# A transformer layer on one core: the feed-forward norm in other slots, and another order at the start

## The chip, the core and the metric

The kernel runs on one core of a Trainium2 chip. The core has a matrix engine (TensorE, PE in the profile), a vector engine (VectorE, DVE), an activation engine (ScalarE, ACT), a general one (GpSimd, POOL) and a sequencer that issues most transfers (SyncE, SP); ScalarE can issue transfers too. Sixteen DMA engines carry them. The metric is device time in microseconds (us); smaller is better. Engines wait for each other through semaphores, and each runs its instructions strictly in the order in which they were written.

## The reference, cut to what matters

Two residual branches over 4096 tokens of width 512: windowed attention with rotary positions, and a feed-forward part whose three weights are rounded to -1, 0, 1 times the mean of their absolute values.

```python
def ternary_quant(w):
    scale = jnp.mean(jnp.abs(w)) + EPS
    return jnp.clip(jnp.round(w / scale), -1.0, 1.0) * scale
...
x = x + _layernorm(attention(_layernorm(x), W_qkv, W_out, b_out))   # 16 heads of 32, window 128
x = x + _layernorm(ffn(_layernorm(x), W_up, W_gate, W_down))        # silu(up) * gate, width 2048
```

## The kernel before, in words

The 4096 tokens are eight tiles of 512, and each tile is worked in 32 slots (one slot for a pair of heads and 128 queries: `UNITS`). Slot s is slot u = s mod 32 of tile i = s div 32. Every engine has its own loop over all slots, and what an engine does in a slot, and in which order, is written by hand; nothing is scheduled at run time. In a slot TensorE turns the probabilities of the slot before (up to slot 58; later the DMA does), computes the scores of the slot after next, does some pieces of the filler (Q, K, V of the next head groups, the turned x, the output projection Y), the weighted values of three slots back, and from slot 58 on (`FF_FIRST`) the feed-forward part: `up` in even slots, `gate` in odd ones, and `down`. The feed-forward part goes by halves of 256 tokens, each 16 slots long; `ff_first_slot(half)` is the half's first slot.

Up and gate share one PSUM bank while attention runs. The next `up` waits for `hidden` (VectorE, line 1286), which multiplies the gate product by the other factor and so empties the bank. That factor comes from a tanh on ScalarE (`gate_curve`, line 1035) and `gated` on VectorE (line 1278).

Ahead of a half its tokens go through a layer norm: statistics on VectorE (`ff_statistics`, line 1265; it waits for `x1_done`, the residual on GpSimd, line 841), four small operations on GpSimd (`rstd_of_half`), the norm and an f16 copy on ScalarE (`ff_layer_norm`, line 1021, and `ff_high`, line 1029), the rest in f16 on VectorE (`ff_low`), and a transposing DMA on SP (`turn_hidden_input`, line 585), one for each of the two blocks t of 128 tokens.

The start works on tile 0 alone: x is loaded, normed and turned (`T`), Q, K and V of the first head groups are filled, and the largest absolute value of W gives a power of two that scales them (`w_scale`). Q and K are rotated on VectorE and split into two f16 parts; both go to DRAM (`spill`) and come back in another layout by four transfers each (`Qp`, `Kp`: packs). The first score waits for all eight packs, and so does the first score of every later head group.

Meanwhile the 3 x 8 pieces of the feed-forward weights (0.5 MB each) are loaded twice: once for the sums of absolute values (`load_for_sum` on a queue, `absolute_sum` on ScalarE, line 1065; four buffers, so load m waits for sum m - 4), and once for the rounding (`load_for_cut`, then `to_whole` on GpSimd and `sign` on ScalarE). `sum_slot(m)` and `cut_slot(c)` say in which slot. SP's queue holds all these loads, the spills, packs, carries and turns in one order, and an instruction that waits holds back all behind it.

Of the kernel before, what the change touches and what calls it, by code (L numbers as in the profile page):

```python
# [7 lines left out]
P = 128  # L8
# [54 lines left out]
SUM_FIRST = 2  # L63
# [5 lines left out]
U16 = mybir.dt.uint16  # L69
ROUNDER = 1.5 * 2.0 ** 23  # L70
# [218 lines left out]
def layer(nc, x, w_qkv, w_out, b_out, w_up, w_gate, w_down, cos_t, sin_t, bands, ident_in, out):  # L289
    with ExitStack() as ctx:  # L290
# [138 lines left out]
        x_pow = sem("x_pow")  # L429
        tables_scaled, last_lo_done = sem("tables_scaled"), sem("last_lo_done")  # L430
# [24 lines left out]
        def x_turned(engine, tile):  # L455

            engine.wait_ge(xnT_done, TT * min(tile + 1, T_BY_DMA))
# [21 lines left out]
        def emptied(engine, job):  # L479
# [8 lines left out]
            elif kind == "T":  # L488
                at_least(engine, xnT_done, tile * TT + idx + 1)
# [13 lines left out]
        def sum_slot(m):  # L503

            return SUM_FIRST + (m - AHEAD) * 8 // 5

        def sums_at(s):
            return [m for m in range(AHEAD, 3 * PIECES) if sum_slot(m) == s]
# [26 lines left out]
        def load_for_sum(engine, m):  # L535
# [6 lines left out]
            engine.dma_start(where, weights(n, k * PIECE)).then_inc(sum_loaded[m % 4], 16)  # L542

# [7 lines left out]
        def _(sp):  # L551
# [56 lines left out]
            def pack_q(i, g):  # L608
# [3 lines left out]
                for row, part in enumerate((0, 0, 1, 1)):  # L612
                    sp.dma_start(Qp[row * HD:(row + 1) * HD, g % 2],
                                 spill[0, part].rearrange("(h d) t -> d h t", h=4)).then_inc(q_packed, 16)
# [7 lines left out]
            def pack_k(i, g):  # L622
# [4 lines left out]
                for row, part in enumerate((0, 1, 0, 1)):  # L627
                    sp.dma_start(Kp[row * HD:(row + 1) * HD, g % 2],
                                 spill[1, part].rearrange("(h d) t -> d h t", h=4)).then_inc(k_packed, 16)
# [43 lines left out]
            pack_q(0, 0)  # L673
            pack_k(0, 0)
            for m in range(AHEAD, 3 * PIECES):
                if sum_slot(m) - 4 < 0:
                    load_for_sum(sp, m)
            for t in range(TT):
                load_x(1, t)
            spill_q(0, 1)  # L680
# [3 lines left out]
            sp.dma_start(bias_bc[:], b_out.rearrange("(a n) -> a n", a=1).to_broadcast([P, D])).then_inc(bias_in, 16)  # L684
# [965 lines left out]
```

## Time and profile before

| | |
|---|---|
| median of 3 runs | 1354.56 us (1353.01 to 1355.32) |
| the profiled run, its own time | 1355.11 us |
| its span, first to last instruction | 1352.9 us |
| TensorE busy | 1289.4 us, 95% |
| VectorE busy | 933.2 us, 69% |
| ScalarE busy | 799.1 us, 59% |
| GpSimd busy | 706.4 us, 52% |
| HBM read, written | 84.48 MB, 25.17 MB |

The shares are means over a long middle part, in which TensorE is nearly always busy, and a start and an end, in which it is not. Which engine is waited for has to be read stretch by stretch.

### The profile page before, as it was taken

How to read it: one execution, taken by the hardware profiler on the slowest of the kernel's cores; microseconds unless marked ns; L12 is line 12 of the kernel's file. 1: busy time of each engine (PE TensorE's matmuls, PEld its weight loads, DVE VectorE, ACT ScalarE, POOL GpSimd, SP SyncE). 2: the span in 40 equal slices, each digit the busy share in tenths (PEclk: the TensorE clock that was granted, in tenths of full speed). 3: DMA queues.
4: the chain of work that ended last, by engine and by line, in shares of the span. 5: the costliest groups of instructions: out<-in, count | busy, mean ns of one | idle time of the engine just before them, and what ended most of it. 6: DMA issues, size and time to landing. Idle time of an engine off the chain costs nothing. (4 is left out here: it accounts for less than half of the span.)

```text
span 1352.9 us, 28150 instructions
## 1 busy us (share of the span) xinstructions
PE 1289.4 (95%) x9902; PEld 903.4 (67%) x9902; DVE 933.2 (69%) x2417; ACT 799.1 (59%) x1470; POOL 706.4 (52%) x957
## 2 busy tenths in 40 slices
PE   6697989999999999999999999999999999999997
PEld 3475765766676676766677676766767667666775
DVE  5587877776778766886678767886777767734333
ACT  3598877656556664656556556665656556623332
POOL 2454796645465456545466355555566454516432
PEclk9899999999999999999999999999999999999999
DMA  6797867765678466884677756775767746620100
GB/s 242 238 287 224 240 191 168 151 143 108 136 162 181 103 150 139 159 166 99 149 152 160 142 127 138 157 169 108 152 120 156 146 98 118 123 40 24 30 11 31
DMA packets 397275, 190.73 MB, mean 141 GB/s; under 512 B 318800, under 2 KB 372432, under 8 KB 397136
## 3 DMA queue, kind: packets, MB, share of 16 engines
q1 hardware_dynamic: 396560, 186.85, 61.5%
q10 hardware_dynamic: 576, 2.10, 0.4%
q8 instruction: 79, 1.29, 0.4%
q14 instruction: 60, 0.49, 0.1%
HBM read 84.48 MB, written 25.17 MB: 81 GB/s over the span
## 5 line engine op out<-in xcount | busy, mean ns | idle before, releaser
L1567 PE MATMUL Y<-down_q,room 128*128 128x512 fp8e4 x1024 | 262.2, 379 | 0.6 <-DVE room L1292 0.6
L1491 PE MATMUL J<-xnT,W 128*128 128x512 f32 x512 | 248.1, 611 | 2.4 <-ACT xnT L944 1.6
L982 ACT ACTIVATE prob<-prob,peak 128x256 f32<-128x256 f32 x512 | 230.7, 500 | 14.4 <-DVE peak L1224 14.3
L1224 DVE CUSTOM_DVE_ANT_0 prob<-S,band,neg_score_scale 128x256 f32<-128x256 f32 x512 | 225.8, 479 | 19.3 <-PE S L1431 12.9
L1550 PE MATMUL J<-xT,up_q 128*128 128x256 f16 x1776 | 212.1, 273 | 9.7 <-DVE room L1286 9.7
L1550 PE MATMUL J<-xT,gate_q 128*128 128x256 f16 x1760 | 210.3, 273 | 6.7 <-DVE room L1278 6.7
L1550 PEld LDWEIGHTS J<-xT,up_q 128*128 128x128 fp8e4 x1776 | 172.9, 98 | 55.1 <-DVE room L1286 14.1
L1550 PEld LDWEIGHTS J<-xT,gate_q 128*128 128x128 fp8e4 x1760 | 170.9, 98 | 53.3 <-DVE room L1278 13.7
L833 POOL TENSOR_TENSOR o_n<-o_raw,rinv 128x128 f32<-128x128 f32 x128 | 52.4, 410 | 277.1 <-DVE rinv L1253 277.1
L1035 ACT ACTIVATE room<-J,sig_scale 128x512 f32<-128x512 f32 x111 | 76.2, 687 | 190.8 <-PE J L1550 190.7
L845 POOL TENSOR_TENSOR room<-room 128x512 f16<-128x512 f32 x127 | 147.8, 1164 | 72.3 <-ACT room L1041 72.2
L1041 ACT ACTIVATE room<-room 128x512 f16<-128x512 f32 x128 | 80.2, 627 | 156.4 <-DVE room L1286 155.8
L1278 DVE SCALAR_TENSOR_TENSOR room<-room,J 128x512 f32<-128x512 f32 x111 | 76.3, 687 | 136.9 <-ACT room L1035 136.3
L1239 DVE SCALAR_TENSOR_TENSOR parts<-prob,parts 128x512 f16<-128x512 f32 x198 | 163.8, 827 | 1.9 <-ACT parts L998 1.4
L1466 PEld LDWEIGHTS O<-Vp,turned 128*128 128x128 f16 x1792 | 89.7, 98 | 92.8 <-issue 79.0
L799 POOL TENSOR_TENSOR swp<-swp,sinT 128x512 f32<-128x512 f32 x62 | 96.4, 1555 | 89.9 <-DVE swp L1161 89.9
L1491 PEld LDWEIGHTS J<-xnT,W 128*128 128x128 f32 x512 | 90.7, 196 | 73.6 <-issue 69.2
L1286 DVE SCALAR_TENSOR_TENSOR room<-J,room 128x512 f32<-128x512 f32 x110 | 76.0, 691 | 86.3 <-issue 60.7
L1567 PEld LDWEIGHTS Y<-down_q,room 128*128 128x128 f16 x1024 | 86.3, 97 | 67.7 <-issue 5.6
L1482 PE MATMUL J<-W,xnT 128*128 128x128 f32 x1024 | 129.2, 278 | 0.0
L824 POOL TENSOR_TENSOR split<-rot,split 128x512 f16<-128x512 f32 x64 | 78.0, 1220 | 96.5 <-ACT split L976 89.5
L998 ACT ACTIVATE parts<-prob 128x512 f16<-128x512 f32 x198 | 122.7, 620 | 8.9 <-DMA turned<-parts 8.7
(150 smaller groups left out, 2051.3 us busy)
## 6 DMA issues: line engine op xcount, KB each, us to landing
spill<-split SPq DMA_DIRECT2D x64, 256.0 KB, 2.6
Qp<-spill SPq DMA_DIRECT2D x128, 128.0 KB, 3.0
Kp<-spill SPq DMA_DIRECT2D x128, 128.0 KB, 3.1
x_in<-in_x SPq DMA_DIRECT2D x32, 256.0 KB, 3.4
X<-in_x SPq DMA_DIRECT2D x32, 256.0 KB, 3.1
out_x<-X SPq DMA_DIRECT2D x32, 256.0 KB, 3.0
room<-in_w_gate SPq DMA_DIRECT2D x12, 512.0 KB, 6.3
room<-in_w_down SPq DMA_DIRECT2D x10, 512.0 KB, 5.5
```

The costliest lines, as they stand in the source:

```text
L799: pool.tensor_tensor(swp[:], swp[:], sinT[:], ALU.mult).then_inc(sin_done, 1)
L845: pool.tensor_tensor(h[:, q % HELD, 1, :], hid[:, q % 2, :], h[:, q % HELD, 0, :], ALU.subtract).then_inc(h_lo_done, 1)
L982: e = nc.scalar.activation(prob[:, prob_home(U), a, :], prob[:, prob_home(U), a, :], ACT.Exp, bias=peak[:, prob_home(U), a:a + 1], scale=-1.0)
L998: nc.scalar.activation(parts[:, U % PARTS, 0, :], prob[:, prob_home(U)].rearrange("p h k -> p (h k)"), ACT.Copy, scale=P_SCALE).then_inc(p ...
L1041: nc.scalar.activation(h[:, q % HELD, 0, :], hid[:, q % 2, :], ACT.Copy).then_inc(h_hi_done, 1)
L1224: e = nc.vector.tensor_tensor_reduce(out=prob[:, prob_home(U), a, :], in0=S_ps[U % 2][:, a * 2 * P:(a + 1) * 2 * P], in1=mask[:], scale=ne ...
L1239: nc.vector.scalar_tensor_tensor(parts[:, U % PARTS, 1, :], prob[:, prob_home(U)].rearrange("p h k -> p (h k)"), P_SCALE, parts[:, U % PAR ...
L1466: e = pe.matmul(dst, turned[:, U % TURNED, 4 * part + 2 * a + key_tile, :], v, start=(n == 0), stop=(n == 3))
L1482: e = pe.matmul(dst[:, t * P:(t + 1) * P], xnT[:, c, t * P:(t + 1) * P], W[:, 2, c, g * P:(g + 1) * P], start=(c == 0), stop=(c == DC - 1))
L1491: e = pe.matmul(dst[:], W[:, part, c, g * P:(g + 1) * P], xnT[:, c, :], start=(c == 0), stop=(c == DC - 1))
L1550: e = pe.matmul(dst[:, a * HT * P:(a + 1) * HT * P], w[:, k, c * P:(c + 1) * P], xT[:, half % 2, :, part * DC + k, :], start=(k == 0 and p ...
L1567: e = pe.matmul(Y_ps[t][:], h[:, q % HELD, part, (a * HT + t) * P:(a * HT + t + 1) * P], down_q[:, 2 * pair + a, :], start=(pair == 0 and ...
```

## The change

It does six things. Ones fill a tile at once and TensorE multiplies them by themselves 14 times at first, and 0, 4, 2 and 3 times between the turns of x. The first layer norm goes in two halves, and VectorE, not ScalarE, copies the first two turned blocks. The first Q and K are rotated by tables that are not yet scaled, ahead of the scales, and the scale comes in when they are split, whose second part VectorE makes. Packs of the first group are issued by SP and ScalarE; x of tile 1, bias and Wo are loaded earlier, x of tile 2 later. Sums and their loads have other slots (two of the first four sums now lie in slots 0 and 1), and no weights are loaded between slots 24 and 27. Q and K of tile 1 are filled in three slots, 21 to 23. And the feed-forward layer norm has other slots, for every half.

```diff
-SUM_FIRST = 2
+WARM_UP = [14, 0, 4, 2, 3]
...
-    [("Q", 0, (0, 1))],
-    [("Q", 0, (2, 3))],
-    [("K", 0, (0, 1))],
+    [("Q", 0, (0, 1, 2))],
+    [("Q", 0, (3,)), ("K", 0, (0, 1))],
     [("K", 0, (2, 3))],
+    [],
...
         def sum_slot(m):
-            return SUM_FIRST + (m - AHEAD) * 8 // 5
+            if m < PIECES:
+                return (-2, -1, 0, 1, 2, 4, 5, 6)[m]
+            return PIECES + (m - PIECES) * 3 // 2 + (2 if m >= 3 * PIECES - 2 else 0)
+
+        def load_slot(m):
+            s = sum_slot(m - AHEAD) + 1
+            return -1 if m < AHEAD + 2 else 28 if 24 <= s < 28 else s
...
         def cut_slot(c):
-            return CUT_FIRST + 2 * c if c < CUT_SLOWLY else CUT_FIRST + 2 * CUT_SLOWLY + (c - CUT_SLOWLY) * 2 // 3
+            if c < CUT_SLOWLY:
+                return CUT_FIRST + 2 * c + (1 if c >= CUT_SLOWLY - 2 else 0)
+            return CUT_FIRST + 2 * CUT_SLOWLY + (c - CUT_SLOWLY) * 2 // 3
...
-                for m in range(AHEAD, 3 * PIECES):
-                    if s == sum_slot(m) - 4:
-                        load_for_sum(sp, m)
                 for m in range(3 * PIECES):
-                    if s == cut_slot(2 * m) - 3:
+                    if s == (28 if 24 <= cut_slot(2 * m) - 3 < 28 else cut_slot(2 * m) - 3):
                         load_for_cut(m)
...
-                        if s == ff_first_slot(half) - 6 + 3 * t:
+                        if s == ff_first_slot(half) - 5 + 2 * t:
                             turn_hidden_input(half * HT + t)
-                if 22 <= u < 22 + TT and i + 2 < NM:
-                    load_x(i + 2, u - 22)
+                first_load = 22 if i else 27
+                if first_load <= u < first_load + TT and i + 2 < NM:
+                    load_x(i + 2, u - first_load)
...
-                    if s == first - 9:
+                    if s == first - 8:
                         rstd_of_half(half)
...
-                nc.scalar.activation(split[:, a, 0], rot[:, a, :], ACT.Copy).then_inc(r_hi_done, 1)
+                if n == 0:
+                    nc.scalar.activation(split[:, a, 0], rot[:, a, :], ACT.Identity, scale=w_scale[:]).then_inc(r_hi_done, 1)
...
-                        if s == first - 8 + 2 * t:
+                        if s == first - 6 + 2 * t:
                             ff_layer_norm(half * HT + t)
-                        if s == first - 8 + 4 * t:
+                        if s == first - 6 + 2 * t:
                             ff_high(half * HT + t)
...
+            for t in range(2):
+                job = ("T", t, 0)
+                dve.wait_ge(job_full, NUMBER[job] + 1)
+                nc.vector.tensor_copy(xnT[:, :, t * P:(t + 1) * P],
+                                      J_ps[BANK[NUMBER[job]]][:].rearrange("p (c q) -> p c q", c=DC)).then_inc(first_xnT, 1)
...
-                        if s == first - 13 + 3 * t:
+                        if s == first - 11 + 2 * t:
                             ff_statistics(half * HT + t)
-                        if s == first - 8 + 4 * t:
+                        if s == first - 6 + 2 * t:
                             ff_low(half * HT + t)
...
+            def keep_busy(count):
+                for _ in range(count):
+                    pe.matmul(O_ps[:, 0:P], ones, ones, start=True, stop=True)
```

What this moves on the engines is seen in the order of their instructions, at three places. A row is a line of the code, an operation, what it writes and reads, and how often it stands in a row.

On VectorE at the start, from the maxima over W (`wmax`) to V's split, before (`p_bits` to `neg_score_scale` are the scales):

```order
L1342 TENSOR_REDUCE wmax<-wmax_parts 128x1
L1344 TENSOR_SCALAR p_bits<-wmax_all 128x1
...
L1354 TENSOR_SCALAR neg_score_scale<-p_sq 128x1
L1359 TENSOR_SCALAR cosT<-cosT,w_scale 128x512
L1360 TENSOR_SCALAR sinT<-sinT,w_scale 128x512
L1160 TENSOR_TENSOR rot<-J,cosT 128x512
L1161 STREAM_SHUFFLE swp<-J 128x512
```

and now:

```order
L1394 TENSOR_REDUCE wmax<-wmax_parts 128x1
L1206 TENSOR_TENSOR rot<-J,cosT 128x512
L1207 STREAM_SHUFFLE swp<-J 128x512
L1210 TENSOR_TENSOR swp<-swp,sinT 128x512
L1213 TENSOR_TENSOR rot<-rot,swp 128x512
L1397 TENSOR_SCALAR p_bits<-wmax_all 128x1
...
L1407 TENSOR_SCALAR neg_score_scale<-p_sq 128x1
L1206 TENSOR_TENSOR rot<-J,cosT 128x512
...
L1414 SCALAR_TENSOR_TENSOR split<-rot,w_scale,split 128x512 x2
```

The rotation of Q stands ahead of the scales now, that of K right behind them, and the second parts of both follow on VectorE.

On SP's queue at the start, from the first spills to the first carry, before (`room<-in_w_up` are loads for the sums, `x_in` is x of tile 1):

```order
L606 DMA spill<-split 128x2x512
L620 DMA spill<-split 128x2x512
L613 DMA Qp<-spill 32x4x512 x4
L628 DMA Kp<-spill 32x4x512 x4
L542 DMA room<-in_w_up 128x1024 x2
L555 DMA x_in<-in_x 128x512 x4
L606 DMA spill<-split 128x2x512
L620 DMA spill<-split 128x2x512
L613 DMA Qp<-spill 32x4x512 x4
L628 DMA Kp<-spill 32x4x512 x4
L684 DMA bias_bc<-in_b_out 128x512
L685 DMA Wo<-in_w_out 128x4x512
```

and now:

```order
L560 DMA Qp<-spill 32x4x512 x3
L565 DMA Kp<-spill 32x4x512
L579 DMA x_in<-in_x 128x512 x4
L556 DMA room<-in_w_up 128x1024 x2
L705 DMA bias_bc<-in_b_out 128x512
L706 DMA Wo<-in_w_out 128x4x512
L630 DMA spill<-split 128x2x512
L643 DMA spill<-split 128x2x512
L560 DMA Qp<-spill 32x4x512 x4
L565 DMA Kp<-spill 32x4x512 x4
L556 DMA room<-in_w_up 128x1024 x2
L655 DMA Kc<-Kp 128x4x128
```

Bias and Wo stand ahead of the second round of spills and packs, and the loads for sums 6 and 7 right behind it; the other four packs of the first round are on ScalarE's queue.

On VectorE in slots 77 to 79 (slots 13 to 15 of tile 2), from the second half of the probabilities (`parts`) in slot 77, before:

```order
L1239 SCALAR_TENSOR_TENSOR parts<-prob,parts 128x512
L1324 BN_STATS st_z<-y 128x6
L1326 BN_AGGR mv_z<-st_z 128x2
L1265 BN_STATS st_f<-X 128x6
L1267 BN_AGGR mv_f<-st_f 128x2
L1286 SCALAR_TENSOR_TENSOR room<-J,room 128x512
```

and now, in slot 79:

```order
L1222 TENSOR_TENSOR Vp<-J,Vp 128x16x32
L1285 SCALAR_TENSOR_TENSOR parts<-prob,parts 128x512
L1311 BN_STATS st_f<-X 128x6
L1313 BN_AGGR mv_f<-st_f 128x2
L1332 SCALAR_TENSOR_TENSOR room<-J,room 128x512
```

The statistics of the feed-forward norm (`st_f`, `mv_f`) stand two slots later, again ahead of `hidden`.

## Rows read from the trace of the kernel before

**Rows 1.** The page, part 2: tenths of TensorE's time busy, its granted clock, 40 slices.
```profile
PE   6697989999999999999999999999999999999997
PEclk9899999999999999999999999999999999999999
```

**Rows 2.** Waits of TensorE: us in total, times, the longest.
```profile
PE O L1466 <- DVE o_raw L1248: 12.1, 9, 5.6
...
PE J L1550 <- DVE room L1286: 9.7, 7, 1.5
```

**Rows 3.** Timeline, slots 77 and 78: start, duration; [idle before <-releaser].
```profile
318.25 1.26 POOL L841 TENSOR_TENSOR X<-X,y_sb 128x512 f32<-128x512 f32 x1
...
319.55 0.69 DVE L1265 BATCH_NORM_STATS2 st_f<-X 128x6 f32<-128x512 f32 x1 [2.98 <-POOL X L841]
...
320.38 0.69 DVE L1286 SCALAR_TENSOR_TENSOR room<-J,room 128x512 f32<-128x512 f32 x1
...
321.13 1.92 PE L1550 MATMUL J<-xT,up_q 128*128 128x256 f16 x16 [1.52 <-DVE room L1286]
```

**Rows 4.** Waits of VectorE, 310 to 1160 us.
```profile
DVE st_f L1265 <- POOL X L841: 17.9, 6, 3.0
```

**Rows 5.** Timeline, VectorE's `hidden` in slots 79 and 95.
```profile
328.06 0.69 DVE L1286 SCALAR_TENSOR_TENSOR room<-J,room 128x512 f32<-128x512 f32 x1 [0.99 <-issue]
...
405.18 0.69 DVE L1286 SCALAR_TENSOR_TENSOR room<-J,room 128x512 f32<-128x512 f32 x1 [0.66 <-issue]
```

**Rows 6.** ScalarE and the turn, slots 84 to 86; us from issue to landing.
```profile
353.80 0.69 ACT L1035 ACTIVATE room<-J,sig_scale 128x512 f32<-128x512 f32 x1 [1.86 <-PE J L1550]
...
354.42 1.33 SPq L585 DMA_TRANSPOSE xT<-xs  x1
...
360.77 0.61 ACT L1029 ACTIVATE xs<-xf 128x512 f16<-128x512 f32 x1
...
xT<-xs SPq DMA_TRANSPOSE x1, 3.1
```

**Rows 7.** Timeline of the start, all engines.
```profile
17.23 0.16 DVE L1342 TENSOR_REDUCE wmax<-wmax_parts 128x1 f32<-128x4 f32 x1
...
20.88 0.69 DVE L1160 TENSOR_TENSOR rot<-J,cosT 128x512 f32<-128x512 f32 x1
...
28.74 1.16 POOL L824 TENSOR_TENSOR split<-rot,split 128x512 f16<-128x512 f32 x1 [1.60 <-ACT split L976]
...
32.30 1.86 SPq L628 DMA_DIRECT2D Kp<-spill  x4
...
38.31 0.22 PE L1430 MATMUL S<-Kc,Qp 128*128 128x128 f16 x1 [4.03 <-DMA Kp<-spill]
```

**Rows 8.** Packs' stretch (DMA share, GB/s last); issues of 52.06 and 52.54; ScalarE.
```profile
48.00:54.70 6.70, 6.70 (x50) 4.42 (x48) 6.27 (x19) 6.35 (x14) 4.05 (x4) 1.00 0.94 217
...
Wo<-in_w_out SPq DMA_DIRECT2D x1, 1024.0 KB, 8.7
...
room<-in_w_up SPq DMA_DIRECT2D x1, 512.0 KB, 9.6
...
62.13 1.06 ACT L1065 ACTIVATE room<-room 128x1024 f32<-128x1024 f32 x1 [7.76 <-DMA room<-in_w_up]
```

**Rows 9.** Stretches: PE, PEld, DVE, ACT, POOL busy; PEclk; DMA share, GB/s.
```profile
62.13:101.10 38.97, 32.25 (x300) 25.88 (x300) 31.00 (x102) 37.37 (x77) 19.85 (x28) 0.91 0.90 277
102.53:126.47 23.94, 23.29 (x168) 14.22 (x168) 21.60 (x70) 22.04 (x47) 14.52 (x17) 1.00 0.67 210
```

**Rows 10.** Tile 1 opens: pack issued at 123.92, first score, the stretch behind it.
```profile
Kp<-spill SPq DMA_DIRECT2D x1, 128.0 KB, 7.6
...
131.59 0.27 PE L1430 MATMUL S<-Kc,Qp 128*128 128x128 f16 x1 [5.11 <-issue]
...
131.10:134.50 3.40, 2.91 (x16) 2.94 (x17) 1.21 (x5) 1.43 (x3) 0.44 (x1) 0.50 0.95 314
```

**Rows 11.** Stretch at slots 52 and 53, columns as in group 9.
```profile
202.80:209.60 6.80, 6.06 (x12) 3.00 (x13) 3.91 (x13) 6.80 (x15) 3.35 (x6) 0.50 1.06 277
```

More of the change, by code:

```diff
@@ L542, in load_for_sum, with pack_q_row, pack_k_row @@
             engine.dma_start(where, weights(n, k * PIECE)).then_inc(sum_loaded[m % 4], 16)
+        def pack_q_row(engine, row, g):
+            engine.dma_start(Qp[row * HD:(row + 1) * HD, g % 2],
+                             spill[0, row // 2].rearrange("(h d) t -> d h t", h=4)).then_inc(q_packed, 16)
+        def pack_k_row(engine, row, g):
+            engine.dma_start(Kp[row * HD:(row + 1) * HD, g % 2],
+                             spill[1, row % 2].rearrange("(h d) t -> d h t", h=4)).then_inc(k_packed, 16)
         def cut_chunk(c):
@@ L611, in pack_q @@
                 at_least(sp, score_done, (n - 1) * STEPS)
-                for row, part in enumerate((0, 0, 1, 1)):
-                    sp.dma_start(Qp[row * HD:(row + 1) * HD, g % 2],
-                                 spill[0, part].rearrange("(h d) t -> d h t", h=4)).then_inc(q_packed, 16)
+                for row in range(4):
+                    pack_q_row(sp, row, g)
             def spill_k(i, g):
@@ L626, in pack_k @@
                 at_least(sp, k_carried[g % 2], 16 * (n // 2))
-                for row, part in enumerate((0, 1, 0, 1)):
-                    sp.dma_start(Kp[row * HD:(row + 1) * HD, g % 2],
-                                 spill[1, part].rearrange("(h d) t -> d h t", h=4)).then_inc(k_packed, 16)
+                for row in range(4):
+                    pack_k_row(sp, row, g)
             def carry_k(i, g):
@@ L672, in _ @@
             spill_k(0, 0)
-            pack_q(0, 0)
-            pack_k(0, 0)
-            for m in range(AHEAD, 3 * PIECES):
-                if sum_slot(m) - 4 < 0:
-                    load_for_sum(sp, m)
+            sp.wait_ge(q_spilled, 16)
+            for row in range(3):
+                pack_q_row(sp, row, 0)
+            sp.wait_ge(k_spilled, 16)
+            pack_k_row(sp, 0, 0)
             for t in range(TT):
                 load_x(1, t)
+            for m in range(AHEAD, 3 * PIECES):
+                if load_slot(m) < 0:
+                    load_for_sum(sp, m)
+            sp.dma_start(bias_bc[:], b_out.rearrange("(a n) -> a n", a=1).to_broadcast([P, D])).then_inc(bias_in, 16)
+            sp.dma_start(Wo[:], w_out.rearrange("(c p) n -> p c n", p=P)).then_inc(wo_in, 16)
             spill_q(0, 1)
@@ L692, in _ @@
                     turn(s)
+                for m in range(AHEAD, 3 * PIECES):
+                    if s == load_slot(m):
+                        load_for_sum(sp, m)
                 for move, g, ahead in later[u] if i >= 2 and u in later else moves.get(u, ()):
@@ L721, in _ @@
         def _(pool):
+            pool.memset(ones, 1.0).then_inc(ones_set, 1)
             pool.memset(minus_half[:], -0.5).then_inc(set_up, 1)
@@ L865, in _ @@
             for a in range(2):
-                low(0, a, 0)
-            for a in range(2):
                 times_sin(0, a, 1)
                 add(0, a, 1)
-            for a in range(2):
                 low(0, a, 1)
@@ L1342, in _ @@
             nc.vector.tensor_reduce(wmax[:], wmax_parts[:], AX.X, ALU.max).then_inc(wmax_done, 1)
+            empty(("Q", 0, 0))
             dve.wait_ge(wmax_spread, 1)
@@ L1356, in _ @@
             dve.wait_ge(scales, 7)
-            dve.wait_ge(set_up, 7)
-            dve.wait_ge(table_in, 32)
+            dve.wait_ge(set_up, 6)
+            empty(("K", 0, 0))
+            for a in range(2):
+                dve.wait_ge(r_hi_done, a + 1)
+                nc.vector.scalar_tensor_tensor(split[:, a, 1], rot[:, a, :], w_scale[:], split[:, a, 0],
+                                               ALU.mult, ALU.subtract).then_inc(r_lo_done, 1)
             nc.vector.tensor_scalar(cosT[:], cosT[:], w_scale[:], None, ALU.mult).then_inc(tables_scaled, 1)
@@ L1361, in _ @@
             dve.wait_ge(tables_scaled, 2)
-            for job in PREPARED[:-1]:
+            for job in PREPARED[TT + 2:-1]:
                 empty(job)
```

83 lines of the change are left out of this document (54 added, 29 removed).

## The prediction

> **What bounds the kernel now.** The profiled run took 1355.11 us: 1352.9 of span and 2.2 around it; it lies 0.55 above the median of 1354.56. I read the page's slices first [rows 1]: from the fifth slice (135 us) on, TensorE is at nine tenths or more, so there the time is TensorE's own work and whatever makes it wait. Before that its digits are 6, 6, 9, 7: the start is the loose part. Next come TensorE's waits, longest first [rows 2]: 12.1 us for VectorE's reading of O, and 9.7 us in 7 waits for VectorE's product `hidden` (line 1286). The second is a pattern, and a timeline of one of them shows its cause [rows 3]. At slot 77 VectorE stands at `ff_statistics`, which waits for the residual that GpSimd ends at 318.25 + 1.26 = 319.51; that costs VectorE 2.98, `hidden` behind it starts at 320.38, though its gate product has long been there, and TensorE starts `up` 1.52 late. VectorE makes this wait 6 times, 17.9 us in all, between 310 and 1160 [rows 4]: once a tile, at slot 13 of tiles 2 to 7. In the start, the places to look at are the first score [rows 7], ScalarE's wait for a raw load at 62 us [rows 8], and the score that opens tile 1 [rows 10].
>
> **Feed-forward norm in other slots.** The statistics move from 13 and 10 slots ahead of a half to 11 and 9, that is to slots 15 and 17 of a tile (31 and 1 for odd halves). The residual of token block 0 is in GpSimd's slot 13, that of block 1 in its slot 15, so both are at hand. Six waits of 1.52 fall away: 6 x 1.52 = 9.1, which with a small one of 0.6 is the 9.7 of [rows 2]. What is late next? The statistics' own 0.67 + 0.18 = 0.85 now stands ahead of `hidden` at slots 15 and 31. There VectorE idled 0.99 and 0.66 before it [rows 5]: the first hides all, the second lets 0.2 through, behind which TensorE still has a score, weighted values and `down`, so I charge nothing. ScalarE's first norm and its f16 copy move to the slot where it had 1.86 of idle time before the tanh [rows 6] and take 0.8 + 0.6. GpSimd's four small operations come one slot later, as do the statistics. The turn of block 0 goes one slot later on SP, and in odd halves past four packs and a carry. It lands 3.1 after its issue [rows 6], and ScalarE's second f16 copy waits for it, with the tanh behind. I count zero; it comes back as a rival. Term: -9.1, bounds 0 and -9.7.
>
> **The start, up to the first score.** The ones, the layer norm in two halves and the two copies on VectorE let Q begin about 2 us earlier. That is worth nothing by itself: VectorE's maxima over W wait for W to land and end at 17.23 + 0.16 = 17.4 [rows 7], and Q's rotation stands behind them in the program. If Q were filled by 18 instead of 17.4 the loss would be 0.6. What gains is the rotation without scaled tables: it runs at 17.4 instead of 20.88. It takes 2.9 (20.88 until ScalarE's copy of it, 23.77), so it ends at 20.3. Of the 3.5 from 17.39 to 20.88, which GpSimd's maximum, the scales and two products of the tables took, the seven one-column scales alone stay ahead of K, 0.8 by my estimate: K's rotation ends at 24.0. The two low parts, on VectorE at about 0.7 each (an estimate from line 1286, 0.69 for the same shape), end at 24.7 and 25.4; before, GpSimd ended K's at 28.74 + 1.16 = 29.9 [rows 7]. So the spills start 2.4 and 4.5 earlier. The eight packs follow; K's of before were issued from 32.30 over 1.86 and the score began at 38.31 [rows 7]. Packs move at 217 GB/s with the engines 0.94 busy [rows 8], so 128 KB takes 0.6. From 27.0, with 2.7 for the first landing and seven more at 0.6, the last lands at 33.9; the four x loads (1 MB, 2.6 alone), queued on SP behind its own packs, now share the engines with ScalarE's, which I put at half of that: 35.3, bounds 33 and 38.3. First score 3.0 earlier.
>
> Here a rule bears. In [rows 8] one queue alone keeps the engines 0.94 busy; issuing the packs from two queues can then hardly speed them up. The Trainium skill, "Trainium Kernel Development and Optimization", Key Constraints, says that transfers issued from SP, ScalarE and GpSimd interleave on the same 16 DMA engines and that a second issuer saves issue time alone. By that the last pack lands at 35.3; if two queues carried twice as much it would be 33, and the total 2 us lower; no row of before shows two queues packing at once.
>
> **Slots 0 to 20.** Here ScalarE sets the pace: between 62.13 and 101.10 it is busy 37.37 of 38.97 us [rows 9]. Two of the first four sums move into slots 0 and 1, about 1.25 each with the read of the sum (1.06 for the pass, [rows 8]), so the 3.0 won is nearly used up when ScalarE reaches sum 6, at 53.9 against 62.13 - 7.76 = 54.4 before. Then it waits for the load: that one was issued at 52.5 behind bias and Wo (8.7 to landing), took 9.6 and came at 62.1 [rows 8]. Now bias and Wo go ahead of the second round of spills and packs, and that round waits for them. Transfers from the first spill's landing at 27.0 on: 8 packs 4.8, x and four sums 3 MB 7.8 (at 2.6 a MB), bias and Wo 6.1 (54.7 to 60.8), two spills 1.2, 8 packs 4.8, the load itself 1.3: 26.0, and twice some 1.8 of latency in which nothing is queued: 56.6. Sum 6 is 5.5 earlier, bounds 1.5 and 8.2. One sum more falls before slot 20 (16 is there now): +1.25. Term: -4.3.
>
> **Opening of tile 1.** Q and K of tile 1 now take three slots of the filler, not four, and slot 24 is empty. Before, K's fourth pack took 7.6 to land behind a raw load and an x load, and TensorE stood 5.11 until 131.59, then ran at half clock (0.50, 1.2 of 2.4 GHz) for 3.4 us in which it was busy 2.91 [rows 10]. Now K's spill goes out a slot, some 2.7, earlier (9 slots in the 23.94 us from 102.53 [rows 9], where TensorE is busy 23.29), no load of weights or x is issued between slots 24 and 27, and packs without such neighbours land in 3 to 3.5: about 2.5 to spare. Term: -5.11 and half of 2.91, -1.5. The filler is heaped in slots 21 to 23, and in slot 24 TensorE has less than the other engines: +0.7 as an estimate, a quarter of a slot. Together -5.9, bounds -2 and -6.6. Three loads now meet at slot 28 and the cut that needs the last moved from 29 to 30: 1.5 MB at 2.6 a MB are 3.9, less than the two slots between, so nothing.
>
> **Slots 50 to 54.** With the first norm gone from slot 50, the turned x of tile 2 is emptied sooner; between 202.8 and 209.6 TensorE runs at 0.50 and is busy 6.06 [rows 11]. Half of that, 3.0, could come back; the same ScalarE work returns in slots 52 and 54, so I take 1.5, bounds +1 and -5. The end of the program keeps its order but for the same slots, where VectorE waited under 1 us without harm: nothing.
>
> **Sum.** -9.1 - 4.3 - 5.9 - 1.5 = -20.8: 1355.1 becomes 1334.3, and by the median 1333.8, say 1334.
>
> **Rivals.** (a) The start's gain is eaten: DMA, 0.90 of the time taken from 62 to 101 [rows 9], has no room for the same loads in 8 us less, sums wait again, and of the start only the 5.1 stays: -14.2, 1341. For it speaks that second column; against it, that bias and Wo are out of the way and x goes later. Chance 0.20. (b) The start gains all: sum 6 does not wait (3 more) and the clock stays at 1.0 in 195 to 210 (3.5 more, 5 in all), some of the half clock in the second slice [rows 1] goes too, 1.5: 1326. Chance 0.14. (c) VectorE's wait moves and does not vanish, since slots 15 and 31 have 0.99 and 0.66 only and another wait takes the place: start alone, -11.7, 1343. Chance 0.08. (d) Slower: ScalarE's second f16 copy waits for the later turn in every half. In odd halves the turn stands behind four packs (1.86 to issue in [rows 7]), two turns and a carry; if ScalarE is held over its 1.86 of slack [rows 6], the excess goes to the tanh and to TensorE. A slot of 4.9 less 1.9 is 3.0, in 14 halves 42: 1334 + 42 = 1376. It decides for slower from 1.5 over the slack in each half. Against it: turn issued at 354.42, landed at 357.5, copy at 360.77, 3.2 to spare in even halves. Chance 0.05. (e) Both gains are given back by the changed order elsewhere: 1354, chance 0.03. The forecast has 0.50.
>
> **How the numbers follow.** (a), (b) and (c) lie between 1326 and 1343; with the open bounds of the start on both sides, 1324 to 1347 leaves out (d), (e) and some of the tails, under 2 in 10. A difference under 0.2% (2.7 us) is about what a measurement of this kernel can't tell from none. Faster 0.92, the same 0.03, slower 0.05.
>
> **What the changed profile would show.** VectorE's waits at the feed-forward statistics near 0 and no 1.5 us gap of TensorE at slot 78 of the tiles (right); gaps elsewhere in the tile, or ScalarE waiting at the second f16 copy for `xT` (wrong, (c) or (d)). First score at 33 to 36; ScalarE's longest wait for `room` under 4; no gap before the score that opens tile 1, and no half clock after it. If the first sums' wait stays at 6 us or more, or the gap at tile 1 is still 3 or more, the start's terms are wrong.

## The result: 1346.85 us, and the profile after

| | before | changed |
|---|---|---|
| median (7 runs each, beside each other) | 1354.56 us | 1346.85 us (1344.38 to 1350.13) |
| ratio, 95% interval | | 0.9951 [0.9939, 0.9964] |
| the profiled run, its own time; its span | 1355.11; 1352.9 us | 1346.84; 1344.7 us |

The change makes the kernel faster by 7.7 us by the medians; by the interval of the ratio it is 4.9 to 8.3. The prediction said 20.8 (1334, with a range from 1324 to 1347): the direction is right, the size less than half. That 1346.85 still lies within the range, by 0.15, is luck: the range left out rival (d), and it was at (d)'s place that the time was lost. One step accounts for most of it, the turn of the feed-forward input, counted at zero. It costs 11.2 us by the medians (11 to 13 by all measures).

TensorE's line of the page answers to [rows 1]: the first four slices are now at 8, 7, 7 and 8, where 6, 6, 9 and 7 stood.

```profile
PE   8778989999999999999999999999999999999997
...
PEclk9899999999999999999999999999999999999999
```

TensorE's waits (us in total, times, the longest), to set against [rows 2]:

```profile
PE J L1611 <- DVE room L1324: 13.5, 16, 2.4
PE O L1523 <- DVE o_raw L1294: 12.4, 13, 2.5
...
PE S L1487 <- DMA Kp<-spill: 6.1, 1, 6.1
```

The wait for `hidden` (9.7) has left this list. The wait for `gated` (L1324; `gate` follows it) has grown to 13.5 in 16 times. Before, it was 6.7 in 15:

```profile
PE J L1550 <- DVE room L1278: 6.7, 15, 1.0
```

A timeline of one such place, from 427 us on, shows the chain (start, duration; in brackets the idle time before and its releaser):

```profile
427.21 2.40 SPq L560 DMA_DIRECT2D Qp<-spill  x4
...
429.65 0.48 SPq L659 DMA_DIRECT2D Vc<-Vp  x1
...
430.23 1.29 SPq L609 DMA_TRANSPOSE xT<-xs  x1
...
433.58 0.63 ACT L1068 ACTIVATE xs<-xf 128x512 f16<-128x512 f32 x1 [4.72 <-DMA xT<-xs]
434.12 0.67 ACT L1074 ACTIVATE room<-J,sig_scale 128x512 f32<-128x512 f32 x1
...
434.85 0.68 DVE L1324 SCALAR_TENSOR_TENSOR room<-room,J 128x512 f32<-128x512 f32 x1
...
435.59 1.92 PE L1611 MATMUL J<-xT,gate_q 128*128 128x256 f16 x16 [0.94 <-DVE room L1324]
```

SP issues four packs and a carry and only then the turn of block 0, at 430.23. ScalarE's second f16 copy (L1068) overwrites what the turn reads and waits 4.72 for it. The tanh (L1074) is behind the copy, `gated` behind the tanh, `gate` behind `gated`. ScalarE's waits give the whole:

```profile
ACT xs L1068 <- DMA xT<-xs: 37.2, 13, 5.9
```

Before, it never waited there. The six longest, 4.3 to 5.9 us, are those of odd halves; even halves wait up to 2.6. The prediction had named this wait as a sign of being wrong, by its rivals (c) or (d). What ScalarE has to spare takes up most of it; TensorE loses 0.54 to 2.45 at seven places between 279 and 1136 us, 9.8 together, and behind the last of them runs at half clock for 3.4 us. Six of the places follow odd halves. The last and longest follows an even half, at the end of attention, where slots are shorter (some 3.1 us between the scores at 1128.6 and 1131.7) and a distance of one slot is shorter with them:

```profile
1135.63 2.98 PE L1611 MATMUL J<-xT,gate_q 128*128 128x256 f16 x16 [2.45 <-DVE room L1324]
```

VectorE's statistics behave as predicted. In slot 79 they start without a wait, and `up` follows without a gap, where [rows 3] had 2.98 and 1.52:

```profile
319.74 0.69 DVE L1311 BATCH_NORM_STATS2 st_f<-X 128x6 f32<-128x512 f32 x1
...
320.81 0.69 DVE L1332 SCALAR_TENSOR_TENSOR room<-J,room 128x512 f32<-128x512 f32 x1 [0.17 <-PE J L1611]
...
323.59 1.91 PE L1611 MATMUL J<-xT,up_q 128*128 128x256 f16 x16
```

**The start.** How early a slot is, read from VectorE's first work on its scores, against the trace of before: slot 0 is 1.7 us early, slot 9 5.4, slot 20 2.3, slot 27 is 1.7 late, slot 33 4.5 early, slot 58 5.8, slot 248 11.3, the last instruction 8.2. These are differences of two single traces, and the start itself varies: of two other kernels with the start of before, the norm alone is 2.5 early at slot 9, and the norm alone with the old turns 1.7 late. So 5.4 us are won by slot 9, give or take 2, and all of it is gone at slot 27. Two waits take it. The first, at 71 us, on ScalarE and GpSimd:

```profile
71.17 0.69 POOL L897 TENSOR_SCALAR parts<-parts,inv_mean 128x512 f32<-128x512 f32 x1 [4.22 <-DMA parts<-in_w_up]
...
71.89 0.72 ACT L1112 ACTIVATE up_q<-parts,minus_rounder 128x512 fp8e4<-128x512 f32 x1 [2.95 <-POOL parts L897]
```

The load of the first piece to be rounded, issued at 64.46, lands at 71.1 and holds GpSimd, and so ScalarE. The wait for a sum's load, 7.76 in [rows 8], is down to 2.0. The second wait is at the score that opens group 3 of tile 0, 1.95 us, with a stretch at half clock behind it in which TensorE is busy throughout (last row below; columns as in [rows 9]):

```profile
105.15 0.22 PE L1487 MATMUL S<-Kc,Qp 128*128 128x128 f16 x1 [1.95 <-issue]
```

```profile
28.00:36.00 8.00, 2.30 (x6) 0.76 (x4) 0.64 (x1) 0.63 (x1) 3.68 (x3) 0.86 0.86 259
33.81:44.05 10.24, 6.97 (x22) 3.86 (x23) 4.36 (x18) 2.88 (x6) 2.99 (x3) 0.50 0.99 376
105.49:108.90 3.41, 3.41 (x6) 1.35 (x6) 2.49 (x8) 1.28 (x3) 0.17 (x1) 0.50 1.10 361
```

The queue shows why K of group 3 is late. SP's issues from 83 us on:

```profile
83.76 4.10 SPq L556 DMA_DIRECT2D room<-in_w_down  x2
87.98 0.39 SPq L630 DMA_DIRECT2D spill<-split  x1
92.36 2.03 SPq L560 DMA_DIRECT2D Qp<-spill  x4
```

The second of the two loads for sums waits for its buffer, and the spill of Q stands behind it. The change had put these loads ahead of the spills and packs of their slot.

The opening of tile 1 is what was predicted: its score waits 0.34 us in place of the 5.11 of [rows 10], with no half clock behind it, and between slots 31 and 33 the changed kernel gains 5.9.

### The profile page after: what moved, and what is told of

The parts are those of the page before. It is cut to its first block, busy times and chain, and to the rows that moved or that the text cites. A ratio compares the mean times of both kernels' runs of the same rounds, so it can differ in the third digit from the quotient of the medians.

```text
span 1344.7 us, 28312 instructions
## 1 busy us (share of the span) xinstructions
PE 1292.1 (96%) x9948; PEld 906.8 (67%) x9948; DVE 933.8 (69%) x2421; ACT 797.2 (59%) x1468; POOL 707.3 (53%) x959
## 4 chain that ended last, share of the span: by engine, by line
PE 78%; DVE 5%; DMA 5%; ACT 3%; POOL 3%; issue 3%; SPq 2%; ACTq 0%; POOLq 0%; DVEq 0%
PE J L1611 27%; PE Y L1628 15%; PE J L1548 11%; PE J L1558 7%; PE J L1539 7%; PE S L1611 5%; PE O L1523 3%; PE S L1491 2%; DMA xT<-xs 2%; SPq L560 1%; DVE prob L1270 1%; DVE room L1324 1%; DMA W<-in_w_qkv 1%; DMA spill<-split 1%; ACT prob L1021 1%
## 5 line engine op out<-in xcount | busy, mean ns | idle before, releaser
L1548 PE MATMUL J<-xnT,W 128*128 128x512 f32 x512 | 244.8, 605 | 1.3 <-ACT xnT L980 1.2
L1021 ACT ACTIVATE prob<-prob,peak 128x256 f32<-128x256 f32 x512 | 229.7, 498 | 14.9 <-DVE peak L1270 14.7
L1611 PE MATMUL J<-xT,gate_q 128*128 128x256 f16 x1760 | 211.3, 274 | 13.5 <-DVE room L1324 13.5
L1074 ACT ACTIVATE room<-J,sig_scale 128x512 f32<-128x512 f32 x111 | 76.1, 686 | 194.7 <-PE J L1611 194.7
L1324 DVE SCALAR_TENSOR_TENSOR room<-room,J 128x512 f32<-128x512 f32 x111 | 76.2, 686 | 155.1 <-ACT room L1074 155.1
L1285 DVE SCALAR_TENSOR_TENSOR parts<-prob,parts 128x512 f16<-128x512 f32 x198 | 167.9, 848 | 1.5 <-ACT parts L1037 1.5
L1539 PEld LDWEIGHTS J<-W,xnT 128*128 128x128 f32 x1024 | 121.0, 192 | 4.3 <-issue 3.8
```

The source lines that it names most:

```text
L1021: e = nc.scalar.activation(prob[:, prob_home(U), a, :], prob[:, prob_home(U), a, :], ACT.Exp, bias=peak[:, prob_home(U), a:a + 1], scale=-1.0)
L1285: nc.vector.scalar_tensor_tensor(parts[:, U % PARTS, 1, :], prob[:, prob_home(U)].rearrange("p h k -> p (h k)"), P_SCALE, parts[:, U % PAR ...
L1539: e = pe.matmul(dst[:, t * P:(t + 1) * P], xnT[:, c, t * P:(t + 1) * P], W[:, 2, c, g * P:(g + 1) * P], start=(c == 0), stop=(c == DC - 1))
L1548: e = pe.matmul(dst[:], W[:, part, c, g * P:(g + 1) * P], xnT[:, c, :], start=(c == 0), stop=(c == DC - 1))
L1611: e = pe.matmul(dst[:, a * HT * P:(a + 1) * HT * P], w[:, k, c * P:(c + 1) * P], xT[:, half % 2, :, part * DC + k, :], start=(k == 0 and p ...
```

## The experiments

Twelve kernels, five rounds each, in three groups; kernels of a group ran beside the same runs of before (medians 1354.78, 1354.63 and 1355.90), so ratios compare better across groups than times. Differences in us are between medians where nothing else is said.

### The norm alone

```diff
-if s == ff_first_slot(half) - 6 + 3 * t:
+if s == ff_first_slot(half) - 5 + 2 * t:
     turn_hidden_input(half * HT + t)
...
-if s == first - 9:
+if s == first - 8:
     rstd_of_half(half)
...
-if s == first - 8 + 2 * t:
+if s == first - 6 + 2 * t:
     ff_layer_norm(half * HT + t)
-if s == first - 8 + 4 * t:
+if s == first - 6 + 2 * t:
     ff_high(half * HT + t)
...
-if s == first - 13 + 3 * t:
+if s == first - 11 + 2 * t:
     ff_statistics(half * HT + t)
-if s == first - 8 + 4 * t:
+if s == first - 6 + 2 * t:
     ff_low(half * HT + t)
```

> The kernel before with one part of the change alone: the slots of the feed-forward norm (statistics 11 and 9 slots ahead of a half, the four small operations 8, norm and both f16 parts 6 and 4, turns 5 and 3). Theory: the six gaps of 1.5 us ahead of `up` go, but the turn of block 0 now stands only one slot ahead of the second f16 copy, and in odd halves behind four packs and a carry; ScalarE waits for it, the tanh behind it is late, and TensorE waits 0.5 to 2.4 us at `gate` once a tile. From slot 58 to 248 the whole change gained 5.5 us by its trace, so this kernel should be at 1348 to 1350, with ScalarE's wait for the turn at 25 to 40 us in all. Rival: the norm is worth the 9.1 us of the prediction and the start's changes cost the rest: 1345 to 1346.

Measured: 1351.45, ratio 0.9974 [0.9963, 0.9986], so 3.3 us faster. ScalarE waits 37.8 us for the turn and TensorE 14.2 for `gated`. The mechanism holds, with a gain smaller than I expected; the rival (9.1) falls.

### The start alone

The changed kernel with the lines above turned round again.

> The changed kernel with the feed-forward norm in the slots of before: the start alone. Theory: slot 58 is 5.7 us early in the changed kernel's trace, so 1348 to 1350, the gaps of 1.5 us at `up` back, those at `gate` as small as before (6.7 us in all). Rival: part of the 5.7 is the norm's own first half (slots 50 to 54, 2.3 us): 1351 to 1352. Second rival: the start gives nothing and slot 58 is reached early only to wait: 1354.

Measured: 1350.57, ratio 0.9968 [0.9957, 0.9980]: 4.2 faster, between theory and the first rival. Slot 58 is 6.6 early by the trace, and slot 248 6.7: without the norm's edit the middle gains nothing. The two parts, 3.3 and 4.2, add to 7.5 of the 7.7.

### The turns alone back in their old slots

```diff
-if s == ff_first_slot(half) - 5 + 2 * t:
+if s == ff_first_slot(half) - 6 + 3 * t:
     turn_hidden_input(half * HT + t)
```

> The changed kernel, with only the turns of the feed-forward input back in the slots of before (6 and 3 slots ahead of a half). Theory: the turn of block 0 is then issued ahead of the packs and has two slots until the second f16 copy; ScalarE's 13 waits for it (37.2 us) vanish, and with them the gaps at `gate`, 9.8 us in seven of them, and the half clock at 1136 us: 1335 to 1339. Rival: the gaps at `gate` come from the work that ScalarE and VectorE now have in these slots (norm and copy side by side), not from the turn: 1345 to 1347. Second rival: SP, held by the earlier turn, delays the turns of the probabilities behind it: 1347 or more, with new waits of TensorE for `turned`.

Measured: 1335.68 (1334.38 to 1336.28), ratio 0.9855 [0.9842, 0.9868], 11.2 faster than the changed kernel by the medians and 13 by the two ratios. By the traces the changed kernel needs 12.1 us more from slot 58 to the end. The same place as above:

```profile
422.46 1.26 SPq L609 DMA_TRANSPOSE xT<-xs  x1
...
425.24 1.91 PE L1611 MATMUL J<-xT,gate_q 128*128 128x256 f16 x16
...
428.85 1.96 SPq L560 DMA_DIRECT2D Qp<-spill  x4
429.34 0.63 ACT L1068 ACTIVATE xs<-xf 128x512 f16<-128x512 f32 x1
```

The turn goes out 6.4 us ahead of the packs, the copy does not wait, `gate` does not either. TensorE's busy time between 230 and 1130 us, first number behind the length, before, changed and in this kernel:

```profile
230.00:1130.00 900.00, 887.68 (x6914) 620.94 (x6912) 663.44 (x1706) 540.93 (x992) 487.98 (x642) 1.00 0.68 140
```
```profile
230.00:1130.00 900.00, 891.80 (x6965) 624.55 (x6966) 667.48 (x1716) 543.92 (x1000) 491.43 (x645) 1.00 0.69 141
```
```profile
230.00:1130.00 900.00, 898.73 (x7043) 631.64 (x7041) 677.88 (x1736) 551.32 (x1012) 496.61 (x649) 1.00 0.70 142
```

Idle time there is 12.3, 8.2 and 1.3 us. Both rivals fall: neither the work in these slots nor SP is the cause. The Trainium skill, "DMA: Bandwidth & Descriptors", Rules for kernel authors, advises to issue a transfer early and to wait on its semaphore late; this run agrees, one slot's distance being worth 11.2 us.

### The norm alone, with the old turns

The kernel before with the first diff of this section, without its first edit (that of the turns).

> The kernel before with the feed-forward norm alone in its new slots, but the turns left where they were (6 and 3 slots ahead of a half). Theory: the norm's slots and the start are worth their own gains, so this one gains what the changed kernel with the old turns gains over the start alone: 1350.6 - 1335.7 = 14.9, that is 1339.7, between 1338 and 1341.5, and TensorE waits under 1 us for `hidden` and some 4 us for `gated`. Rival: the prediction's 9.1 is what these slots are worth and the rest came from the two together: 1345 to 1346.

Measured: 1338.06, ratio 0.9879 [0.9861, 0.9898], by which it is 16.4 faster (13.8 to 18.8). The rival's 9.1 falls. TensorE does not wait for `hidden` any more, and for `gated` as expected:

```profile
PE J L1550 <- DVE room L1278: 4.1, 10, 0.8
```

These slots are worth 15 to 16 us once the turn is early.

### The loads for sums behind the moves

```diff
-                for m in range(AHEAD, 3 * PIECES):
-                    if s == load_slot(m):
-                        load_for_sum(sp, m)
                 for move, g, ahead in later[u] if i >= 2 and u in later else moves.get(u, ()):
                     ...
                 if u == 19 and i + 1 < NM:
                     load_tables(i + 1)
+                for m in range(AHEAD, 3 * PIECES):
+                    if s == load_slot(m):
+                        load_for_sum(sp, m)
```

> The changed kernel, with the loads for the sums put back behind the spills, packs and carries of their slot in SP's queue. Theory: a load that waits for its buffer holds the spill and the packs behind it; with the loads behind them K of group 3 arrives before its score at 103 us, its gap of 1.95 us and the half clock behind it (about 1.5) go: 1343 to 1344. Rival: what delays the packs is that raw loads fill the DMA engines, whichever comes first; the gap stays above 1 us: 1346 to 1347. Second rival: sums get their data later, ScalarE waits again at 50 to 60 us: 1348 or more.

Measured: 1344.88, ratio 0.9932 [0.9919, 0.9946], 2.0 faster than the changed kernel, where the intervals still overlap, and 0.9 above what the theory gave. The traces are plainer. The spill of Q goes out at 83.72, 4.3 us earlier, and the score of group 3 does not wait:

```profile
83.24 0.38 SPq L556 DMA_DIRECT2D room<-in_w_down  x1
83.72 0.41 SPq L630 DMA_DIRECT2D spill<-split  x1
86.96 0.37 SPq L556 DMA_DIRECT2D room<-in_w_down  x1
```

```profile
102.52 0.22 PE L1487 MATMUL S<-Kc,Qp 128*128 128x128 f16 x1
```

Slot 27 is 2.6 us early where it was 1.7 late. From slot 20 to 27 the three kernels with the new start and these loads first (the changed one, the start alone, the turns back) lose 3.1 to 5.0 us against before; the kernels with the new start and the loads behind lose at most 0.6. The rival, that raw loads fill the engines whichever comes first, falls for this gap.

### Both edits

The last two diffs of the changed kernel together (turns and loads).

> The changed kernel with both edits of the two runs that helped: the turns in the slots of before, and the loads for the sums behind the spills, packs and carries of their slot. Theory: two separate causes, so the gains add: 1335.7 - 2.0 = 1333.7, between 1332 and 1335. Rival: the 2.0 of the second was spread between profiled runs and not the queue's order: 1335 to 1337, with the gap ahead of the score of group 3 (1.95 to 3.0 us at 101 to 103 us) still there.

Measured: 1332.20, ratio 0.9827 [0.9808, 0.9847], as the theory has it. There is no gap ahead of the score of group 3.

### The first piece to be rounded earlier

```diff
-if s == (28 if 24 <= cut_slot(2 * m) - 3 < 28 else cut_slot(2 * m) - 3):
+if s == (4 if m == 0 else 28 if 24 <= cut_slot(2 * m) - 3 < 28 else cut_slot(2 * m) - 3):
     load_for_cut(m)
```

> As the run with both edits, and the load of the first piece to be rounded goes two slots earlier, directly behind the spill of Q of group 2 and ahead of its packs. Theory: at 71 us ScalarE waits 2 to 3 us for the first rounding, which waits for that piece (it landed 7 us after its issue, behind the raw loads for sums); 5.4 us won by slot 9 are 2 less behind this wait. With the piece there early the gap of 2.0 to 2.5 us at 75 us goes and the whole is 1.5 to 2.5 us faster than with both edits alone: 1331 to 1332. Rival: the DMA engines are full there and the packs or the next sums come later by the same 1.3 us, or ScalarE's own work, 19.2 of 20 us from 80 to 100, is the bound: no change, within 0.7.

Measured: 1328.99 (1326.86 to 1330.50), ratio 0.9803 [0.9784, 0.9822], 3.2 less than both edits alone, more than the 1.5 to 2.5 of the theory, though the intervals of the two ratios overlap. The traces are plainer here too. The first rounding on GpSimd now starts when its turn comes, and ScalarE's part does not wait:

```profile
65.21 0.69 POOL L897 TENSOR_SCALAR parts<-parts,inv_mean 128x512 f32<-128x512 f32 x1
```

```profile
68.93 0.71 ACT L1112 ACTIVATE up_q<-parts,minus_rounder 128x512 fp8e4<-128x512 f32 x1
```

The gap of TensorE at 75 us goes from 2.50 to 0.63, and slot 20 is 6.4 early, not 2.5. From slot 9 to 20 the seven kernels with the new start and without this edit lose 2.4 to 4.0 us against before, the four with it at most 0.8. This is the fastest version of the study: 1.97% under before and, by the two ratios, 1.5% under the change.

### Ones ahead of the first score

```diff
                     keep_busy(WARM_UP[g + 1])
+            keep_busy(12)
             score(0)
```

> As the run with both edits, with 12 more multiplications of ones between the last fill and the first score, about 2.7 us in a gap of 3.5 to 6.1. It asks whether the half clock of 6.8 us or more behind that gap can be kept away, and what it costs. Theory: TensorE is busy nearly all of the half-clocked 6.8 us, so half of 6 comes back: 2 to 3 us faster than with both edits alone. Rival: behind the first score VectorE, ScalarE and transfers set the pace (sums wait at 52 us for their load anyway) and the time is the same within 0.7, though the clock stays up.

Measured, on top of both edits: 1330.53, ratio 0.9814 [0.9796, 0.9831], against 0.9827 [0.9808, 0.9847] without. The granted clock in the stretch from 33 to 42 us is 1.00 and not 0.62, yet slot 58 is 9.4 early against 9.6. Right behind it TensorE waits 2.56 for VectorE's work on the turned probabilities (`turned`), where it waits 0.46 and 0.93 without these ones, and behind that wait, from 44.5 us on, it runs at half clock for 3.4 us after all. So the half clock came later and half as long. By the trace the rival holds; whether the 1.7 of the medians is anything stays open.

### No ones at all

```diff
-WARM_UP = [14, 0, 4, 2, 3]
+WARM_UP = [0, 0, 0, 0, 0]
```

> As the run with both edits, with no ones at all in the start. My prediction counted the ones at nothing, since Q's rotation stands behind the maxima over W, which wait for W. By that the time is the same within 0.7 us and the first score as early. Rival: without them the fills of Q and K run at half clock until 18 us as before, Q and K of the next groups are filled later, and the first score comes 1 to 3 us later: 1 to 3 us slower.

Measured, on top of both edits: 1333.39, ratio 0.9836 [0.9819, 0.9854], 1.2 slower with overlapping intervals. Full clock is granted from 16.6 us on and not from 6.5; the first work on scores is 0.4 later, slot 58 1.4. Between my zero and the rival; at most a little over 1 us.

### Bias and Wo behind the second round

On top of the fastest version:

```diff
-            sp.dma_start(bias_bc[:], ...)
-            sp.dma_start(Wo[:], ...)
             spill_q(0, 1)
             ...
             pack_k(0, 1)
+            sp.dma_start(bias_bc[:], ...)
+            sp.dma_start(Wo[:], ...)
```

> The fastest kernel so far (1329.0: both edits and the earlier piece), with bias and Wo back behind the second round of spills and packs, ahead of the loads for sums 6 and 7, as before the change. Theory (a step of the prediction): they keep the DMA engines from the loads of sums 6 and 7, which then land 3 to 6 us later; ScalarE waits for `room` again and slot 9 comes 2 to 4 us later: 1331 to 1333. Rival: the second round then comes earlier by the same transfers, so that only their order changes: within 0.7 of 1329.0.

Measured: 1330.98, ratio 0.9818 [0.9802, 0.9833] against 0.9803 [0.9784, 0.9822]. ScalarE waits 4.8 us for the load of a sum and not 2.8; slot 9 is 4.0 early and not 7.1, slot 58 10.8 and not 12.4. By the trace the theory holds, at about 1.5 to 3; the times alone don't separate the two.

### Q and K of tile 1 in four slots

```diff
-    [("Q", 0, (0, 1, 2))],
-    [("Q", 0, (3,)), ("K", 0, (0, 1))],
-    [("K", 0, (2, 3))],
-    [],
+    [("Q", 0, (0, 1))],
+    [("Q", 0, (2, 3))],
+    [("K", 0, (0, 1))],
+    [("K", 0, (2, 3))],
```

> The fastest kernel so far (1329.0), with Q and K of tile 1 filled in four slots, 21 to 24, as before the change; no raw loads between slots 24 and 27, as now. Theory (a step of the prediction): K's spill goes out a slot later, its packs land up to 2.7 us later and the score that opens tile 1 waits again, with some half clock behind: 1330 to 1332. Rival: it was the raw load and the x load among the packs that cost the 5.1 us, and the slot does not matter: within 0.7 of 1329.0, and no wait of TensorE for packs at 116 to 122 us.

Measured, on top of the fastest version: 1329.20, ratio 0.9801 [0.9786, 0.9817]. No difference: the rival holds. The score that opens tile 1 waits a little more, 1.07 us against 0.41, and gives it back. So the 5.1 us were not the slot of the filler. That leaves the neighbours of the packs in the queue, by elimination alone: no run put raw loads back among these packs.

### All packs of the first group on SP

```diff
+            for row in range(4):
+                pack_q_row(sp, row, 0)
+            sp.wait_ge(k_spilled, 16)
+            for row in range(4):
+                pack_k_row(sp, row, 0)
...
-            pack_q_row(act, 3, 0)
             act.wait_ge(k_spilled, 16)
-            for row in range(1, 4):
-                pack_k_row(act, row, 0)
```

> The fastest kernel so far (1329.0), with all eight packs of the first group on SP's queue; ScalarE issues none, and its loads for sums 2 and 3 still wait for both spills. Theory (the rule weighed in the prediction: two queues share the same engines and save issue time alone): issuing takes 3.8 us and not 1.9, the transfers of eight packs take 4 to 5 us anyway, so the first score is within 1 us of the 33.7 of that kernel and the time within 1.0 of 1329.0. Rival one: two queues carry more together, the first score comes 2 to 3 us later, 1331 to 1332. Rival two: on one queue nothing stands among the packs but ScalarE's two loads, x comes behind all of them, and the last pack lands earlier than 33.9 to 36.3: 1 to 2 us faster.

Measured, on top of the fastest version: 1329.40, ratio 0.9807 [0.9793, 0.9821], no difference. But not as any of the three had it: the first score comes 4.6 us later.

```profile
38.70 0.27 PE L1485 MATMUL S<-Kc,Qp 128*128 128x128 f16 x1 [9.15 <-DMA Kp<-spill]
```

ScalarE, with nothing to pack, issues its two loads at 27.3, ahead of most packs, which land behind them. Slot 9 is then only 2.8 behind the fastest version, slot 58 1.4: ScalarE's wait of 2.8 us for a load of W_up, which that version still has, is gone. A first score that is late by 4.6 cost 0.4 in the median, with ScalarE's two loads earlier in exchange.

## Why the prediction was wrong, step by step

**The norm's slots** (-9.1 predicted; -3.3 alone, -14.9 to -16.4 with early turns). That the six waits of 1.52 fall is right, and so is their cause. The step that failed is "The turn of block 0 goes one slot later on SP ... I count zero". I tested it on one even half [rows 6], with 3.2 us to spare. Odd halves were decisive, and a timeline of the kernel before, 414 to 440 us, tells their spare time (durations min/median/max, first and last start; below, issue to landing):

```profile
L1029 ACT ACTIVATE xs<-xf x2: 616/624/631, 421.0 to 436.0; 128x512 f16<-128x512 f32 x2
...
L585 SPq DMA_TRANSPOSE xT<-xs x1: 1279/1279/1279, 430.9 to 430.9; - x1
...
DMA to landing us min/median/max: 3.6/3.6/3.6
```

The turn landed at 430.9 + 3.6 = 434.5, the copy ran at 436.0: 1.5 to spare. In the other five odd halves between 270 and 1065 us it was 0.1 to 2.2. Turn to copy were two slots; the change leaves one, some 4.9 less, so a wait of about 3.4 was to be expected there, where 4.72 was measured; the four packs and the carry now ahead of it in the queue are part of that. I had moved the turn and not noticed that the distance to its reader halved. Rival (d) named the right place, chain and halves, but priced it as an excess over ScalarE's slack of 1.86 that goes to TensorE whole in 14 halves (+42), and so was dismissed at 0.05. ScalarE waited in 13 halves, 37.2 us in all, of which TensorE lost 9.8 and some half clock.

The gain of the clean slots was too small in my sum: per tile, the trace of before has a gap of 1.51 at `up` and one of 0.47 at `gate`; I charged only the first.

```profile
422.97 1.92 PE L1550 MATMUL J<-xT,gate_q 128*128 128x256 f16 x16 [0.47 <-DVE room L1278]
```

Six times both are 11.9. By the traces, 32 slots in the middle take 156.6 us before and 154.25 with new slots and old turns, so a tile gains 2.3, six of them 14, and what lies behind slot 248 another 1. The 0.3 a tile that are not in the two gaps stay open.

**First score** (-3.0; -1.9 in the trace of the changed kernel). The rotation, its price and VectorE's low parts came as worked out: the last low part ends at 25.8, predicted 25.4. The last pack landed at 36.3 and not 35.3, with x and also loads for sums, which I had not counted there, on the engines at the same time. Four more kernels with the same start up to there gave -3.6 to -4.7, and two with the start of before -1.6 and +0.1, so one pair of profiles fixes this size only to about 1.5 us. It is a step on the way to slot 20 and no term of the sum. It seems to carry little weight, by the run with all packs on SP, where earlier loads made up for part of it.

On the rule of the Trainium skill weighed there ("Trainium Kernel Development and Optimization", Key Constraints), that queues share the engines: from 28 to 36 us, with packs from two queues and x among them, the engines were 0.86 busy at 259 GB/s (first row of the stretches above), against 0.94 at 217 from one queue [rows 8]. That agrees: nothing near twice as much.

**Slots 0 to 20** (-4.3 by slot 20, with what the first score wins in it; -2.3 in the trace of the changed kernel, -2.5 to -4.2 in four more with the same start). Of the 5.4 won by slot 9, most was lost again. The sums' wait fell as worked out, from 7.8 to 2.0, and bias and Wo have a part in it. What I did not ask is what is late next: the first piece to be rounded, whose load stands in the same queue behind loads for sums. Moved two slots up it gave 3.2 us. Rival (a) foresaw that the start's gain would be eaten, for want of room for the same loads in less time; but room there was, as the same loads in another order show. The order of the queue was wrong.

**Slots 20 to 31** (nothing predicted; +3.7). That loads for sums now stand ahead of spills and packs within a slot was in the code and I charged it nothing. It costs 2.0 to 3.5 us by the medians, the wait of 1.95 and the half clock behind it.

**Opening of tile 1** (-5.9; -5.9 from slot 31 to 33). Right in size, and the packs, now without raw loads as neighbours, land in time; that the neighbours are the cause is argued and not shown. That the earlier fill has a part in it is not borne out.

**Slots 50 to 54** (-1.5; -2.3 from slot 47 to 58). The size is about right: 1.4 to 2.8 in the eleven kernels of the experiments with the norm's new slots, 1.1 in the start alone. The reason holds in part only: the half clock between 202.8 and 209.6 [rows 11] is gone in the changed kernel, but in seven of the eleven a half clock of 3.4 us stands between 188 and 210 us. My reading of [rows 1], nine tenths from the fifth slice on, passed over the sixth, which was 8 and still is.

With the three delays repaired the kernel stands at 1329, 25.6 under before: the turn 11.2, the queue's order 3.5, the first piece 3.2, on top of 7.7. In its trace slot 20 is 6.4 early, the opening of tile 1 gives 5.8, slots 47 to 58 give 1.4, and what follows gives 14.6. So the gains that I worked out were there, and larger; what I missed were three waits that stood behind the ones removed or came with the new order.

## What to carry to other kernels

When a transfer is moved, measure the distance from it to the instruction that waits for it, in every phase of the pattern, and not in the one that happens to be on the screen; a queue position behind other transfers counts as part of that distance. Ask of each stall removed which instruction is late next on the same engine, and whether its input could come earlier: three such answers were worth more here than the change. In a queue that is worked in order, put what waits for a buffer behind what somebody waits for.

## What the runs showed of the hardware

In the changed kernel the granted clock fell to half level (1.2 GHz) at short idle stretches of quite different length: within 6.1 us without work ahead of the first score, and behind gaps of 1.95 and 2.45 us at 103 and 1133 us, while one of 2.51 at 76 left it up. The ten kernels with ones ahead of the turns of x were granted full clock (2.4 GHz) from 4.1 to 7.0 us on, the four without from 13.8 to 18.5; in the run without ones, the multiplications of a fill start 0.86 us apart up to 16.3 us and 0.43 from 16.9 on. The moment is not the program's alone: before and the norm alone have the same start and got it at 18.5 and 13.8. The ones were worth at most a little over 1 us of time. Holding the clock up over the first score changed the clock in that stretch and not the time of slot 58: TensorE waited for `turned` instead.

A transposing DMA of the feed-forward input took 3.0 to 6.9 us from issue to landing in the 32 of before, 22 of them at most 3.5, so a single one that is measured need not be the one that decides.
